# Attention loads issued from SyncE instead of GpSimd, and a fifth slot for the exponentials

### Which function is being tuned?

```python
# x: [16, 2048, 1024]; 16 heads of 64
x = x + _layernorm(attn(_layernorm(x), z_q, b_q, z_k, b_k, w_v, b_v))
x = x + _layernorm(ffn(_layernorm(x), W_r, W_k, W_v, mu_r, mu_k))

# attn: Q and K by a Poincare-ball fully connected layer, V by a linear one
scores = einsum('bhqd,bhkd->bhqk', Qh, Kh) / sqrt(64)
out = einsum('bhqk,bhkd->bhqd', softmax(scores), Vh)

# ffn: xr, xk mix each token with the one before it
r = sigmoid(einsum('btc,dc->btd', xr, W_r))
k_act = square(relu(einsum('btc,dc->btd', xk, W_k)))
out = r * einsum('btc,dc->btd', k_act, W_v)
```

### What was edited?

The loads of K, Q and V (`emit_loads`) are issued from SyncE's queue (`Y`) instead of GpSimd's (`G`), with the same waits, sizes and semaphores. `PT` has five slots instead of four; a chunk's slot is its running number in the block modulo 5, and the wait for a free slot goes by the last matmul that read that slot. The buffers behind `PT` in the same allocation move by 2,048 bytes per partition.

```diff
@@ -178,7 +178,7 @@
     Ksl = pool.alloc(2 * SEQ, BF16)
     Qsl = pool.alloc(2 * QB, BF16)
     vsl = pool.alloc(2 * (16 * 130 + 64), BF16)
-    PT = pool.alloc(4 * 1024, BF16)
+    PT = pool.alloc(5 * 1024, BF16)
     attn_fm2 = [pool.alloc(NCH * QB, BF16),
                 pool.alloc(NCH * QB, BF16)]
     attn_tm = pool.alloc(4 * D, BF16, "attn_tm")
@@ -1018,20 +1018,21 @@
             tk_evac = [None] * 8
             tk_pvg = {}
             tk_exp = {}
+            slot_last = dict(cy["pvg"])
 
             def emit_loads(pr, base=base):
                 sl = pr % 2
                 sname = "y_l%d" % sl
                 wk = [tk_qkl[pr - 2] if pr >= 2 else cy["qkl"][sl]]
                 wv_ = [tk_pv[pr - 2] if pr >= 2 else cy["pv"][sl]]
-                G(lambda g, pr=pr, sl=sl: g.dma_start(
+                Y(lambda y, pr=pr, sl=sl: y.dma_start(
                     out=Ksl[:, sl * SEQ:(sl + 1) * SEQ],
                     in_=s_kfm[pr, :, :]), waits=wk, inc=16, sem=sname)
-                G(lambda g, pr=pr, sl=sl, base=base: g.dma_start(
+                Y(lambda y, pr=pr, sl=sl, base=base: y.dma_start(
                     out=Qsl[:, sl * QB:(sl + 1) * QB],
                     in_=s_qfm[pr, :, base:base + QB]), waits=wk,
                   inc=16, sem=sname)
-                tk = G(lambda g, pr=pr, sl=sl: g.dma_start(
+                tk = Y(lambda y, pr=pr, sl=sl: y.dma_start(
                     out=vsl[:, sl * 2144:sl * 2144 + 2080].rearrange(
                         "p (k x) -> p k x", k=16),
                     in_=s_vaug[:, :, 130 * pr:130 * (pr + 1)].rearrange(
@@ -1048,7 +1049,7 @@
 
             def emit_pv(pr, c):
                 sl = pr % 2
-                po = (c % 4) * 1024
+                po = ((pr * 16 + c) % 5) * 1024
                 tk = None
                 vof = sl * 2144 + c * 130
                 T(lambda t, c=c, po=po, vof=vof: t.matmul(
@@ -1065,6 +1066,7 @@
                     start=(c == 0), stop=(c == 15),
                     skip_group_check=True), inc=1)
                 tk_pvg[(pr, c)] = tk
+                slot_last[(pr * 16 + c) % 5] = tk
                 if c == 15:
                     tk_pv[pr] = tk
 
@@ -1099,13 +1101,8 @@
                         tk_qkl[pr] = tk_qk
                     if c >= 1:
                         emit_pv(pr, c - 1)
-                    if c >= 4:
-                        wslot = tk_pvg.get((pr, c - 4))
-                    elif pr >= 1:
-                        wslot = tk_pvg.get((pr - 1, 12 + c))
-                    else:
-                        wslot = cy["pvg"].get(12 + c)
-                    po = (c % 4) * 1024
+                    po = ((pr * 16 + c) % 5) * 1024
+                    wslot = slot_last.get((pr * 16 + c) % 5)
                     tk_exp[(pr, c)] = Sc(
                         lambda s, reg=reg, po=po: s.activation(
                             PT[:, po:po + 1024], psc[:, reg:reg + 1024],
@@ -1164,7 +1161,7 @@
             cy["pv"] = [tk_pv[6], tk_pv[7]]
             cy["evac"] = tk_evac[7]
             cy["exp"] = {14: tk_exp[(7, 14)], 15: tk_exp[(7, 15)]}
-            cy["pvg"] = {12 + i: tk_pvg[(7, 12 + i)] for i in range(4)}
+            cy["pvg"] = dict(slot_last)
             bnd_cur["evac7"] = tk_evac[7]
             pend_b = bnd_cur
```

### What does the profiler show before the change?

One profiled execution on the slowest core, in us unless ns is written; L12 is line 12 of the kernel. 1 busy time (PEld: TensorE's weight loads), 2 busy tenths in 40 slices (PEclk: granted clock), 3 DMA queues, 4 the chain that ended last, 5 costly groups with the idle time before them and its releaser, 6 DMA issues.

```text
span 3432.0 us, 27922 instructions; the slowest of 8 cores (3406.0 to 3432.0 us)
## 1 busy us (share of the span) xinstructions
PE 1858.3 (54%) x7360; PEld 561.0 (16%) x7360; DVE 1456.5 (42%) x2455; ACT 1685.1 (49%) x1721; POOL 315.2 (9%) x448
## 2 busy tenths in 40 slices
PE   0373472276675675774315463425766857757705
PEld 0131120011121121121102221101111211211202
DVE  2255544211534543544624555540135344444464
ACT  0144635476673764763102644655767557457401
POOL 0001011111100100100000011011111011011000
PEclk9975676588798898897667776767888978978957
DMA  5412113522322313312152122062232132142121
GB/s 80 108 50 46 43 34 63 100 69 48 72 70 62 86 51 78 79 42 50 25 110 80 37 68 48 10 115 69 68 68 79 27 105 67 27 105 67 27 61 37
DMA packets 196761, 217.10 MB, mean 63 GB/s; under 512 B 145152, under 2 KB 145280, under 8 KB 196608
## 3 DMA queue, kind: packets, MB, share of 16 engines
q0 software_dynamic: 59648, 181.48, 21.0%
q1 hardware_dynamic: 136960, 33.84, 6.0%
HBM read 169.03 MB, written 42.21 MB: 62 GB/s over the span
## 4 chain that ended last, share of the span: by engine, by line
ACT 34%; PE 25%; DVE 21%; DMA 9%; issue 7%; SPq 2%; DVEq 1%; POOL 1%; ACTq 1%; POOLq 0%
ACT pool L1110 20%; PE psc L682 3%; PE psc L645 3%; PE p_attA L1054 3%; PE psc L954 3%; DVE dump L371 3%; DVE dump L368 3%; PE psc L929 2%; DMA pool<-s_vaug 2%; PE psc L1085 2%; PE p_attB L1062 2%; ACT pool L537 2%; ACT pool L540 2%; ACT pool L526 2%; DMA w_sb<-wvT 2%
## 5 line engine op out<-in xcount | busy, mean ns | idle before, releaser
L1110 ACT ACTIVATE pool<-psc 128x1024 bf16<-128x1024 f32 x1024 | 1049.0, 1024 | 652.1 <-PE psc L1092 573.2
L1054 PE MATMUL p_attA<-pool 128*128 128x512 bf16 x1024 | 424.7, 415 | 389.0 <-ACT pool L1110 244.6
L1085 PE MATMUL psc<-pool 64*128 64x512 bf16 x1024 | 419.9, 420 | 199.2 <-DMA pool<-s_vaug 199.2
L1115 DVE CAST pool<-p_attA 1x512 bf16<-1x512 f32 x64 | 43.8, 685 | 946.2 <-PE p_attB L1062 924.9
L1062 PE MATMUL p_attB<-pool 128*128 128x512 bf16 x1024 | 426.5, 416 | 0.0
L1092 PE MATMUL psc<-pool 64*128 64x512 bf16 x1024 | 420.0, 420 | 0.0
L682 PE MATMUL psc<-w_sb,pool 128*128 128x512 bf16 x512 | 152.9, 468 | 277.6 <-DVE pool L697 277.6
L904 PE MATMUL psc<-pool,w_sb 128*128 128x512 bf16 x512 | 122.1, 391 | 194.8 <-DVE pool L889 186.0
L1054 PEld LDWEIGHTS p_attA<-pool 128*128 128x128 bf16 x1024 | 99.7, 97 | 715.5 <-issue 715.5
L1085 PEld LDWEIGHTS psc<-pool 64*128 64x128 bf16 x1024 | 91.4, 94 | 673.0 <-issue 673.0
L461 PE MATMUL psc<-dump,ones_bf 128*128 128x512 bf16 x64 | 34.6, 562 | 277.4 <-DVE dump L455 277.0
(11 more groups left out here) (132 smaller groups left out, 2651.2 us busy)
## 6 DMA issues: line engine op xcount, KB each, us to landing
pool<-s_vaug POOLq DMA_DIRECT2D x64, 520.0 KB, 6.0
pool<-s_kfm POOLq DMA_DIRECT2D x64, 512.0 KB, 3.7
pool<-x POOLq DMA_DIRECT2D x8, 2048.0 KB, 8.7
pool<-x POOLq DMA_DIRECT2D x32, 512.0 KB, 5.5
out<-pool POOLq DMA_DIRECT2D x32, 512.0 KB, 2.9
s_vaug<-pool POOLq DMA_DIRECT2D x32, 260.0 KB, 2.3
s_qfm<-pool POOLq DMA_DIRECT2D x32, 256.0 KB, 4.8
s_kfm<-pool POOLq DMA_DIRECT2D x32, 256.0 KB, 4.6
```

What stands on the lines that cost most here:

```text
L1054: T(lambda t, c=c, po=po, vof=vof: t.matmul(p_attA[:, :], vsl[:, vof:vof + 128], PT[:, po:po + 512], start=(c == 0), stop=(c == 15), skip_ ...
L1085: T(lambda t, kof=kof, qof=qof, reg=reg: t.matmul(psc[:, reg:reg + 512], Ksl[0:64, kof:kof + 128], Qsl[0:64, qof:qof + QB], start=True, st ...
L1110: lambda s, reg=reg, po=po: s.activation(PT[:, po:po + 1024], psc[:, reg:reg + 1024], AF.Exp, scale=0.125),
```

### How fast was the old version?

| | before |
|---|---|
| time, median of 3 runs | 3411.56 us (3409.66 to 3414.56) |
| profiled execution, its time | 3433.78 us |
| span of the slowest core in it | 3432.0 us |
| PE busy | 1858.3 us (54%) |
| ACT busy | 1685.1 us (49%) |
| DVE busy | 1456.5 us (42%) |
| POOL busy | 315.2 us (9%) |
| granted TensorE clock, mean of that core | 0.792 |

### What was expected?

The prediction put TensorE's idle waits for each block's first loads, queued behind stores that wait for VectorE, on the path: 3411.6 us less 150 at six boundaries plus 15 given back gives 3277 us, range 3250 to 3320.

### What happened to the run time?

The edit saved 4.1% of the run time.

The changed kernel took 3277.54 us (median of 8 runs, 3275.56 to 3280.63) against 3416.65 us for the kernel before in the same comparison: a ratio of 0.959, with a 95% interval of 0.9574 to 0.9606. That is 139 us less.

The account below looks back on a forecast made before the run.

Parts of the forecast that it names:

- The 150 us: Six boundaries between query blocks: TensorE's idle waits for the first loads should all go, 199.2 - 2 x 24.6 = 150 us.
- the two stage starts: Starts of the attention stage of the two sequences: loads must follow the store of K, so nothing shortens these; first took 24.61 us.
- The step that the loads would be there before they are needed: At a block boundary on SyncE: the first pair's data would lie there by about 1086, 10 us after issue at 1075.4.
- The picture of a boundary: One boundary's GpSimd queue: denominators' row, four output stores waiting for VectorE, only then the loads; TensorE idle 27.69 us.
- The fifth slot: Fifth PT slot: does nothing, since slot and score waits share a TensorE counter and the scores' value is higher.
- The 15 us given back: At boundaries, old block's division and layer norm overlap earlier head pairs, pair 2's loads queue: 2 to 3 us each.
- The hit to within 1 us: Whole kernel: forecast 3277 us, range 3250 to 3320, chance 0.88 of being faster.
- One step: SyncE's queue in the new block: pair 2's loads queue behind line 779's transposes, counted within the 2 to 3 us loss.
- The way to a slower kernel: Loads landing much later from SyncE: 4 us more on each of 64 load triples gives 3518 us; chance 0.08 slower.

### Why was the prediction right, and where it was not?

**The main cause** is where the first loads of a query block stand in a queue's order. On GpSimd they stood behind the store of the denominators and, at four of the six boundaries between blocks, behind four output stores, all of which wait for VectorE; TensorE stood still for 149.8 us at the six. On SyncE they go out before the old block's last pair has ended. On one core in the same two executions TensorE's wait for V fell from 199.4 us in eight pieces to 46.0 us in two. It was tested from both sides: with every load left on GpSimd, but the first two of each block placed ahead of those stores, the kernel took 0.9656 of the time before; with every load on SyncE, but those two made to wait for VectorE as before, it took 0.9873. The whole change gave 0.959.

**The 150 us**, forecast as the total wait less the two stage starts, held: 149.8 us at the six boundaries, all gone, and 3.6 us more at the stage starts, which were to stay as they were. The step that the loads would be there before they are needed held too: they were issued 12.5 us before TensorE needed them (from 1026.54 on, for 1039.01), and the load of V lands 5.3 us behind its issue (median). The picture of a boundary, drawn from one with output stores, does not fit the first boundary of each sequence, which has none and gave 14.5 and 16.4 us; the sum did not depend on it.

**The fifth slot** was forecast to do nothing, because its wait is on the same counter as the scores' wait and has the lower value. Alone it gave a ratio of 1.0008 (0.998 to 1.0036), and the queue alone gave the whole 0.959.

**The 15 us given back**, forecast for work of the old block that now runs against the new block's pairs, measured 20.1 us more wait of TensorE for VectorE's copies. The part that was forecast is there but small: the transposes of the old block start as late as before (12.3 us behind the store of the denominators, 12.1 before), against the pairs, and TensorE's waits for the copies of pair 1 grew from 17.8 to 22.3 us over the six blocks. The larger part was not in the forecast: at a boundary the first V matmul now waits some 4 us for the copy of the old block's last sums, 23.0 us over the six, which had been hidden in the wait for the loads. It could have been read beforehand: at the start of pairs 1 and 4 the same wait took 2.9 to 3.0 us on average in the kernel before. The waits for the copies of pair 2 fell in turn from 51.6 to 44.0 us. The waits that the two traces name give 153.4 - 20.1 = 133 us. The times of the blocks agree: over the six blocks that follow another one, core 3 took 1490.5 us with the fifth slot alone, whose time is that of the kernel before, and 1357.4 us after the change, 133 us less. The comparison of the slowest cores gives 139 us; the 6 us between them are not assigned.

**The hit to within 1 us is luck.** The kernel before measured 3416.65 us in the comparison and not the 3411.6 us from which the forecast started, so the saving was 139 us where 135 were forecast; and inside the 15 us a cost that was not foreseen was met by a gain that had been booked as a cost.

**One step was wrong in sign.** The forecast counted it as a loss that the loads of pair 2 queue behind the old block's transposes on SyncE. Against leaving them on GpSimd it is a gain. With only the loads of pairs 2 and 3 put back on GpSimd the kernel took 0.9643 (0.9617 to 0.9669) instead of 0.959, and pairs 1 and 2 of a block took 24.7 and 28.0 us instead of 23.2 and 26.6. On GpSimd these loads run beside the transposes and ahead of the quarters of x, both of which VectorE awaits; its waits for them were 71.9 us instead of 54.9; in the kernel before they were 49.9. So the place on SyncE keeps off most of a cost that the earlier start of the block would bring, and without it the change would have given 15 to 20 us less. Between a plain share of the DMA engines and the order of issue as the reason, the runs do not decide.

The Trainium skill's page "DMA: Bandwidth & Descriptors", section "Issuing engines are not separate DMA queues", says that transfers from all issuing engines run on the same 16 DMA engines and interleave, so that issuing from several saves only the issuing time. The waits of VectorE that change with the queue of two loads fit the interleaving; the main gain here, though, is not issuing time but the time for which a load stood behind another transfer's wait.

**The way to a slower kernel**, loads landing later from SyncE, did not come about: the V load took a median of 5.3 us from issue to landing on the slowest core, against 6.0 us from GpSimd.

### What carries over to other kernels?

A queue issues in order, so a load whose own conditions are met waits for whatever the transfers ahead of it wait for. Read at each stage start which transfer stands ahead of the awaited one and what that one awaits, and move the load ahead of it, to another queue or within its own: most of the gain here needed no other queue. Before booking a queue's extra order as a loss, look at which transfers it keeps apart, and expect the next wait, hidden until now, to take over part of the freed time.

### What did the runs show of the hardware?

The 512 KB loads of x, whose issue did not change, landed sooner once the loads of K, Q and V had left GpSimd's queue. The issues of core 3, before and then after (KB each, median us to landing):

```profile
pool<-x POOLq DMA_DIRECT2D x32, 512.0 KB, 5.7
```

```profile
pool<-x POOLq DMA_DIRECT2D x32, 512.0 KB, 3.6
```

With the loads of pairs 2 and 3 alone back on GpSimd the median was 4.4 us, and with all loads on GpSimd and the first two ahead 6.8 us.

Behind the 4.06 us wait at a boundary TensorE ran at its lower clock for a while. Busy time by stretch on core 4 after the change (the number behind POOL's is the granted TensorE clock):

```profile
1030.00:1039.00 9.00, 6.82 (x30) 1.71 (x30) 8.32 (x13) 7.67 (x8) 0.00 (x0) 1.00 0.53 126
...
1043.60:1049.00 5.40, 5.33 (x14) 0.85 (x14) 4.41 (x6) 2.64 (x3) 0.57 (x1) 0.50 0.22 80
1049.70:1058.00 8.30, 6.39 (x31) 1.64 (x30) 4.08 (x4) 7.45 (x8) 1.24 (x3) 1.00 0.57 184
```

The clock was at its upper level, 2.4 GHz, up to the wait, at the lower one, 1.2 GHz, for the 5.4 us of matmuls behind it, and at the upper one again. A wait of 4 us was followed by the same low stretch as the 27.69 us before the change, after which the 5.6 us from 1115.4 ran at 0.50 as well (core 0):

```profile
1115.40:1121.00 5.60, 4.54 (x14) 0.77 (x14) 0.00 (x0) 3.35 (x4) 0.00 (x0) 0.50 1.11 242
```

The 2.90 us wait at the start of the next pair on core 4 has such matmuls behind it too, of 0.61 us at 1067.42 and 1068.93 instead of 0.38. So these stretches did not go with the long waits.
